# Inputs of the first batch reordered along the position chain, modulation as columns, and a reworked second FFN, in a fused adaLN block

### What does this kernel compute?

```
mod = (silu(c) @ wmod).reshape(2, 6, 1, 128)            # sa, ca, ga, sb, cb, gb; ga, gb pushed to |g| >= 0.25
h = layernorm(x) * (1 + ca) + sa
x = x + ga * attn(h);   h = layernorm(x) * (1 + cb) + sb;   x = x + gb * ffn(h)

attn: q, k, v = linear(h);  qp = h @ Wtq.T + btq        # two "position" numbers per token
      dist = |qp_i - qp_j|^2;  threshold = mean(dist) + 1.25 * std(dist)
      valid = (dist <= threshold) & causal, and forward_bias(qp_i - qp_j) != 0
      out = h + softmax(where(valid, q k / sqrt(128), -inf)) v Wo + bo + 0.1 * ((qp / |qp|) @ Wfq.T + bfq)
ffn:  scores = sigmoid(h @ router.T); best 4 of 16 experts out of the best 2 of 4 groups, weights normalized, * 2.5
      routed = sum_e w_e * (silu(h gate_e) * (h up_e)) down_e;  plus 2 shared experts of the same shape
```

### What was edited?

Start. ACT issues c, wmod and three matrices, SP the rest; x of batch 0 comes in four parts with a semaphore each, and x of batch 1 behind the first expert weights. The order of batch 0's inputs is written out by hand for each engine (`first`); statistics, roots and normalization go group by group; the first two of six modulation columns are made ahead of the others. Gates and terms are computed as columns (one number a partition, `tcol`, `modulation_columns`, `norm_columns`, `gates_and_terms`) and spread by a product of `ones` with twelve scaled identity matrices (`diag`, `spread_columns`). The features come ahead of most projections and all values; four of the eight remainders come in the attention's first three slots. Normalized x is kept (`xn` has 16 blocks), so that the base starts from it, in place, with seven instructions in three parts. POOL waits for the features before the first base, and splits one lot of weights at the start instead of two.

FFN. In batch 0 the gate is the scale of ACT's copy. In batch 1 it is multiplied into the down weights (five pieces; `down_piece` is up to four experts of `dx`), and the experts are added to x directly. The two shared experts add up in PSUM before one addition, `gp` holds four experts instead of three, and the last routing goes in twelve parts, one every fourth step. The hunks that carry this:

```diff
-HELD = 3
+HELD = 4
...
-BASE_AT = {first + every * n: (g, n) for g, first, every in ((1, 0, 1), (2, 6, 2), (3, 17, 3)) for n in range(5)}
+BASE_PARTS = 3
+BASE_AT = {first + every * n: (g, n) for g, first, every in ((1, 0, 1), (2, 8, 2), (3, 20, 2)) for n in range(BASE_PARTS)}
 THIRD = PIECE // 3
-WEIGHTS_AT = {first + n: (2 + lot, n) for lot, first in enumerate((8, 17)) for n in range(3)}
-ROOTS = 3 + CH
+WEIGHTS_AT = {first + n: (1 + lot, n) for lot, first in enumerate((3, 13, 25)) for n in range(3)}
+PROJECTIONS = (((0, 5), (4, 3), (5, 7), (1, 5), (6, 7), (2, 5), (7, 7), (3, 5)),
+               tuple((m, m % 2) for m in range(2 * CH)))
+LATE_PROJECTIONS = {0: (4, 5), 1: (6,), 2: (7,)}
+FINE = 2
-DOWN_HIGH_AT = CHUNKS_BEFORE[BLK] + 3
-DOWN_LOW_AT = DOWN_HIGH_AT + 1
-PART_EVERY = 1
-LATE_STEPS = 5 + PART_EVERY * ROUTE_PARTS
+DOWN_PIECE = PER
+DOWN_PIECES = -(-EX // DOWN_PIECE)
+DOWN_AT = CHUNKS_BEFORE[BLK] + 1
+ADDS = E + 1
+LATE_STEPS = 5 + ROUTE_PARTS
+SPREAD_PARTS = {6 + 4 * n: n for n in range(FINE * ROUTE_PARTS)}
+LATE_END = max(SPREAD_PARTS) + 1
...
-            sp.dma_start(x[:, 0:BLK, :], batch_view(hs)[:, 0:BLK, :]).then_inc(x_loaded, 16)
-            sp.dma_start(c2[:, :], cvec).then_inc(small_loaded, 16)
-            sp.dma_start(wm[:, :], wmod).then_inc(small_loaded, 16)
-            for dst, src in ((wq, Wq), (wk, Wk), (wv, Wv), (wo, Wo), (rw, router_w), (wtq, Wtq), (wfq, Wfq)):
-                sp.dma_start(dst[:, :], src).then_inc(small_loaded, 16)
+            for g in range(CH):
+                lot = slice(g * PER, (g + 1) * PER)
+                sp.dma_start(x[:, lot, :], batch_view(hs)[:, lot, :]).then_inc(x_loaded[g], 16)
+            for dst, src in ((wo, Wo), (wv, Wv), (rw, router_w)):
+                sp.dma_start(dst[:, :], src).then_inc(mats_loaded, 16)
+            sp.dma_start(wfq[:, :], Wfq).then_inc(cols_loaded, 16)
...
-                    chain.step(pool.tensor_tensor(share[:, :, :], own, spread_token(mv[:, lot, 0:1]), ALU.subtract))
-                    chain.settle()
-                    change(spread_token(rs[:, lot].unsqueeze(2)), ALU.mult)
-                if part_of == 1:
-                    change(spread(3), ALU.mult)
-                    change(spread(2), ALU.add)
-                if part_of in (2, 3):
-                    n = part_of - 2
-                    chain.step(add_to_x()); chain.settle()
-                    chain.step(pool.tensor_tensor(share[:, :, :], spread(n),
-                                                  spread_token(unit[:, lot, n:n + 1]), ALU.mult))
-                    chain.settle()
-                if part_of == 4:
-                    add_to_x().then_inc(base_ready, 1)
+                    chain.step(pool.tensor_tensor(held, held, spread(3), ALU.mult)); chain.settle()
+                    chain.step(pool.tensor_tensor(held, held, spread(2), ALU.add)); chain.settle()
+                else:
+                    n = part_of - 1
+                    chain.step(pool.tensor_tensor(held, spread(n), unit[:, lot, n:n + 1].broadcast_to([P, PER, P]),
+                                                  ALU.mult)); chain.settle()
+                if part_of == BASE_PARTS - 1:
+                    pool.tensor_tensor(own, own, held, ALU.add).then_inc(base_ready, 1)
...
+            def first():
+                for g in range(CH):
+                    norm_root(slice(g * PER, (g + 1) * PER), root(0, "norm", g))
+                for third in range(3):
+                    split(0, third)
+                power(runit[:, :], nrm[:, :], minus_half[:, :], root(0, "unit"))
+                power(sdv[:, :], var[:, :], half[:, :], root(0, "deviation"))
+                pool.wait_ge(feat_ready, 1)
+                for part_of in range(BASE_PARTS):
+                    base(0, 0, part_of)
...
-            act.wait_ge(small_loaded, 16 * SMALL)
+            act.dma_start(c2[:, :], cvec).then_inc(mod_loaded, 16)
+            act.dma_start(wm[:, :], wmod).then_inc(mod_loaded, 16)
+            for dst, src in ((wtq, Wtq), (wq, Wq), (wk, Wk)):
+                act.dma_start(dst[:, :], src).then_inc(mats_loaded, 16)
+            act.wait_ge(mod_loaded, 32)
...
+            def first():
+                act.wait_ge(set_dve, 2)
+                for g in range(CH):
+                    layer_norm(0, 0, g)
+                    if g:
+                        shift(0, 0, g - 1)
+                shift(0, 0, CH - 1)
+                act.activation(warm[:, :], md[:, 0, 0:1], ACT.Exp, scale=0.0)
+                for n, at in enumerate((7, 3, 6)):
+                    act.wait_ge(cols_made, n + 1)
+                    act.copy(spread_cols[:, :, :, :].rearrange("p b n d -> p (b n d)")[:, n * W:(n + 1) * W], bank[at][:, :])\
+                       .then_inc(cols_spread, 1)
+                project_high(0, 0)
+                project_high(0, 1)
+                copy_features(0, 0)
+                copy_features(0, 2)
+                project_high(0, 2)
+                for g in range(2):
+                    copy_spread(0, g)
+                project_high(0, 3)
+                value(0, 0)
+                for g in range(2, CH):
+                    copy_spread(0, g)
+                first_rises(0)
+                value(0, 1)
+                project_high(0, 4)
+                project_high(0, 5)
+                value(0, 2)
+                value(0, 3)
...
+            def first():
+                pe.wait_ge(consts_ready, 1)
+                turn_norm(0, 0, 0)
+                turn_norm(0, 0, 1)
+                pe.wait_ge(set_dve, 3)
+                mm(bank[4][:, 0:P], wv[:, :], wT[:, 2, :], start=True, stop=True)
+                mm(bank[4][:, P:P + 1], wT[:, 2, :], cols[:, 2:3], start=True, stop=True).then_inc(set_pe, 1)
+                token_positions(0, 0)
+                turn_norm(0, 0, 2)
+                token_positions(0, 1)
+                turn_norm(0, 0, 3)
+                token_positions(0, 2)
+                token_positions(0, 3)
+                sum_parts(0, 0)
+                pe.wait_ge(set_dve, 4)
+                spread_columns(0, 7)
+                spread_columns(1, 3)
+                sum_parts(0, 1)
+                spread_columns(2, 6)
+                project(0, 0)
+                pe.wait_ge(cols_spread, 2)
+                project(0, 1)
+                pe.wait_ge(feat_ready, 1)
+                for n in range(4):
+                    if n == 3:
+                        pe.wait_ge(cols_spread, 3)
+                    turn_features(0, n)
+                project(0, 2)
+                for m in range(2):
+                    pe.wait_ge(feat_copied[m], 2)
+                spread(0, 0)
+                spread(0, 1)
+                project(0, 3)
+                pe.wait_ge(set_dve, 5)
+                value(0, 0)
+                spread(0, 2)
+                spread(0, 3)
+                pe.wait_ge(q_ready, 2)
+                value(0, 1)
+                project(0, 4)
+                project(0, 5)
+                value(0, 2)
+                value(0, 3)
...
+                    if d % EX != E:
+                        if adds_before(d) >= 2:
+                            pe.wait_ge(expert_added, adds_before(d) - 1)
+                        both = (d - 1, d) if d % EX > E else (d,)
+                        for k in range(PER):
+                            for at in both:
+                                last = pair(down_bank(d)[:, k * P:(k + 1) * P],
+                                            [gp[:, (at - (NB - 1) * STEPS) % HELD, h, k * P:(k + 1) * P] for h in range(2)],
+                                            [half_of[:, at % EX, :] for half_of in (wd_high, wd_low)],
+                                            start=at == both[0], stop=at == d)
+                        last.then_inc(down_made, len(both))
                 if s < NB * STEPS and not (ends_chunk(s, 3) and smooth(s - 3)):
...
+            def first():
+                input_stats(0, 0)
+                input_stats(0, 1)
+                modulation_columns()
+                input_stats(0, 2)
+                norm_columns()
+                input_stats(0, 3)
+                weights()
+                gates_and_terms()
+                positions(0)
+                moments(0)
+                dve.wait_ge(consts_ready, 1)
+                variance(0)
+                project_low(0, 0)
+                threshold(0)
+                features()
+                unit_positions(0)
+                project_low(0, 1)
+                copy_features(0, 1)
+                copy_features(0, 3)
+                value_weights()
+                project_low(0, 2)
+                copy_spread(0, 0)
+                copy_spread(0, 1)
+                project_low(0, 3)
+                copy_spread(0, 2)
+                copy_spread(0, 3)
...
+                if b + 1 == NB:
+                    q = n - DOWN_AT
+                    if 0 <= q < DOWN_PIECES:
+                        lot, held = down_piece(q)
```

(44 more changed lines are left out.)

677 lines of the change are left out of this document (352 added, 325 removed).

### What does the profiler show before the change?

One profiled execution on the slowest core, in us unless ns is written; L12 is line 12 of the kernel. 1 busy time (PEld: TensorE's weight loads), 2 busy tenths in 40 slices (PEclk: granted clock), 3 DMA queues, 4 the chain that ended last, 5 costly groups with the idle time before them and its releaser, 6 DMA issues.

```text
span 654.2 us, 10977 instructions
## 1 busy us (share of the span) xinstructions
PE 566.1 (87%) x3524; PEld 340.9 (52%) x3524; DVE 506.1 (77%) x1448; ACT 362.7 (55%) x722; POOL 369.3 (56%) x349
## 2 busy tenths in 40 slices
PE   1867877888877799898989999899898699999995
PEld 1845345555653454454545555555464365656563
DVE  3387899998786788647776576757977989898987
ACT  0623666778642634447676767684446355555552
POOL 4559547855104552879976677744224265656563
PEclk9996699998987899999999999999999999999999
DMA  6601000000005321131112111121100000000000
GB/s 183 167 2 36 2 1 1 2 1 1 2 11 110 81 76 42 67 92 63 52 50 65 66 65 33 49 77 53 50 1 17 1 1 18 3 18 1 17 2 17
DMA packets 21840, 26.01 MB, mean 40 GB/s; under 512 B 2628, under 2 KB 11864, under 8 KB 21784
## 3 DMA queue, kind: packets, MB, share of 16 engines
q1 hardware_dynamic: 21784, 25.33, 13.7%
HBM read 23.09 MB, written 2.23 MB: 39 GB/s over the span
## 4 chain that ended last, share of the span: by engine, by line
PE 43%; DVE 34%; issue 9%; ACT 8%; POOL 3%; SPq 1%; DMA 1%; DVEq 0%; ACTq 0%; POOLq 0%
PE bank L1064 7%; PE bank L814 7%; PE bank L815 6%; PE bank L816 6%; DVE row L1333 5%; DVE stage L1547 4%; PE bank L963 4%; ACT stage L754 4%; DVE pen L1339 4%; DVE row L1344 3%; DVE ysb L1526 2%; PE bank L948 2%; PE bank L853 2%; PE bank L923 2%; PE bank L836 1%
## 5 line engine op out<-in xcount | busy, mean ns | idle before, releaser
L603 POOL TENSOR_TENSOR gp<-stage,gp 128x512 f16<-128x512 f32 x72 | 83.6, 1162 | 73.5 <-ACT gp L771 73.5
L589 POOL TENSOR_TENSOR sw<-hid,gp 128x512 f32<-128x512 f32 x64 | 81.9, 1280 | 73.3 <-DVE hid L1473 67.5
L754 ACT ACTIVATE stage<-bank 128x512 f32<-128x512 f32 x144 | 84.8, 589 | 23.3 <-PE bank L816 23.0
L1473 DVE SCALAR_TENSOR_TENSOR hid<-stage,bank 128x512 f32<-128x512 f32 x72 | 49.2, 684 | 58.1 <-ACT stage L754 57.6
L771 ACT CAST gp<-stage 128x512 f16<-128x512 f32 x72 | 44.5, 618 | 72.8 <-DVE stage L1547 72.8
L708 ACT COPY ptr<-bank 128x512 f32<-128x512 f32 (+2 forms) x80 | 41.5, 519 | 76.6 <-PE bank L948 75.9
L546 POOL TENSOR_TENSOR row<-row,dx 128x512 f32<-128x512 f32 (+3 forms) x48 | 55.2, 1154 | 47.3 <-ACT dx L651 47.1
L1064 PE MATMUL bank<-stage,wd 128*128 128x512 f32 x144 | 75.0, 603 | 5.3 <-DVE ysb L1478 5.3
L963 PE MATMUL bank<-v,ptr 128*128 128x128 f32 x544 | 75.9, 280 | 3.7 <-DVE x L1319 3.6
L963 PEld LDWEIGHTS bank<-v,ptr 128*128 128x128 f32 x544 | 69.5, 196 | 6.1 <-issue 4.8
L1526 DVE SCALAR_TENSOR_TENSOR ysb<-bank,comb,ysb 128x128 f32<-128x128 f32 x240 | 67.0, 341 | 0.1
(11 more groups left out here) (256 smaller groups left out, 1318.3 us busy)
## 6 DMA issues: line engine op xcount, KB each, us to landing
gp<-shares SPq DMA_DIRECT2D x64, 256.0 KB, 3.1
out_x<-x SPq DMA_DIRECT2D x8, 256.0 KB, 2.3
stage<-in_L_ffn_gate_w SPq DMA_DIRECT2D x1, 576.0 KB, 7.5
stage<-in_L_ffn_up_w SPq DMA_DIRECT2D x1, 576.0 KB, 4.3
stage<-in_L_ffn_gate_w SPq DMA_DIRECT2D x1, 448.0 KB, 7.1
stage<-in_L_ffn_up_w SPq DMA_DIRECT2D x1, 448.0 KB, 3.5
row<-in_L_wmod SPq DMA_DIRECT2D x1, 384.0 KB
stage<-in_L_ffn_sh_gate_w SPq DMA_DIRECT2D x1, 128.0 KB, 5.7
```

Source lines behind the costliest of these rows:

```text
L589: pool.tensor_tensor(sw[:, s % 2, :], hid[:, s % 2, :], wb[:, n % HELD_WEIGHTS, :], ALU.mult)\
L603: pool.tensor_tensor(gp[:, n % HELD, 1, :], act_g[:, s % 2, :], gp[:, n % HELD, 0, :], ALU.subtract)\
L754: act.activation(sg[:, s % 2, :], gate_bank(s)[:, :], func, scale=half_of / (H_UP * W_UP))\
```

### How fast was the old version?

| | us |
|---|---|
| median of 3 runs | 657.49 (657.36 to 658.61) |
| the profiled execution | 656.01 |
| its span, first to last instruction | 654.2 |
| TensorE busy | 566.1 (87%) |
| VectorE busy | 506.1 (77%) |
| POOL busy | 369.3 (56%) |
| ACT busy | 362.7 (55%) |
| mean granted TensorE clock | 0.96 of full |

### What did the forecast say?

Bound: no engine in the first 68.7 us (a chain of short steps), VectorE in batch 0's attention, TensorE in the first FFN. Terms sum to -25.6: 630.4 profiled, 631.9 against the median; forecast 631 us, range 622 to 639.

### What happened to the run time?

The kernel now needs 3.6% less time.

The changed kernel takes 634.53 us (median of 4 runs, 633.30 to 635.47); the kernel before took 657.51 beside it on the same chip (4 runs). The ratio is 0.9637, 95% interval 0.9613 to 0.966. The profiled execution took 633.30 us with a span of 631.6, against 656.01 and 654.20: 22.7 us less, where the sum said 25.6.

A forecast was written before the change was run, and what follows sets the result against it.

The forecast's parts named there:

- E: First FFN stretch: two of nine base instructions per group go (-2.5), the output's VectorE multiplication goes (-1.5): -4 us.
- A: Loads and norms at the start: first normalization at 10 instead of 18.73, positions 7 us earlier, 31.2 to 24.
- B: Start, positions to features: 26.1 us become 13, features at 37.
- the rival that made this rule the whole of A: Start gains half: loads no earlier, or second issuing engine saves 2 us, not 7 (total about 636); 641 us, chance 0.20.
- C: Features to first attention row: 11.4 us become 16, row at 53 instead of 68.7, -15.7 for the whole start.
- D: Attention of batch 0: two projection remainders of 0.75 us each still to do on VectorE, +1.5 us.
- the slower rival: Attention: POOL's split and base work holds up VectorE's 32 measuring instructions, total up to 665 us; chance 0.04.
- F: Down weights of batch 1: VectorE scales and subtracts five pieces, the first in slots full with routing, +2.5 us.
- G: Second FFN: chunk-end multiplications and the first chunk's routing stall go, spread routing pays +3 back, net -8.5 us.
- The end: After the second FFN: the two instructions between the last addition and the store go, -1.4 us.

The follow-up runs named there:

- the control: The changed kernel itself, unedited, run and profiled once more beside the kernel with three edits together: 631.66 us, ratio 0.9618 to the kernel before.
- the undone rework: The changed kernel with the second batch's FFN, including down weights and last routing, put back as it was before: 640.05 us, ratio 0.9746 to the kernel before.

### Why was the prediction right?

The time was 3.5 us from the forecast (634.5 against 631), inside the range. The mechanisms of the start and of the second FFN were the right ones; that of the first FFN (E) was not, and that the total came so near is in part luck, as the terms show.

**A and B, normalization 10, positions 24, features 37:** 9.88, 23.25 and 34.2. Of A's 8.0 the experiments show 6.2: x in parts (the positions come 4.1 later without them) and the second issuing engine (2.1 later without it); the rest is untested. On the second engine the Trainium skill ("DMA: Bandwidth & Descriptors", section "Issuing engines are not separate DMA queues") grants the issuing time alone; five issues took 2.1 us on SyncE, and 2.1 is what came back, so rule and run agree; the rival that made this rule the whole of A left out the parts. The DMA engines, called nearly idle in the prediction, are busy for 0.33 of the window from 8 to 10 in the earlier trace rows, and for 0.31 in the changed kernel. B took 10.9 instead of 13: the third spread and the projections were priced at the lower clock and ran at the higher (1.88 against 3.76).

**C, first row at 53:** 44.1. The features to the first row took 10 us, not 16. I counted the lower clock for most of it; it stood at 0.50 only from 34.6 to 38.0. But the projections 4 and 5 and the values then lay between this row and the first distances, so that pen 0 came at 47.8: -21.8 where A to C had said -15.7, 6.1 better. Here a term was missed in the good direction and the milestone was badly chosen: a measuring instruction needs no TensorE, the pen behind it does.

**D, +1.5:** +1.1 over the stretch: +2.3 from pen 0 to pen 4, for four remainders of 0.74, of which I had counted two, and 1.2 back by hid 0, for which I have no experiment. Measuring instructions have 319/842/1754 ns (min, median, max) for 318/830/1684 in the earlier trace rows; the slower rival had nothing behind it.

**E, -4:** this failed. Measured +3.0 from hid 0 to hid 60. The step said that two of nine base instructions show as gain, and the output's multiplication. For the base the sign was wrong: crowded into neighbouring slots its parts cost some 2 us (further apart they gain 2.3), which the forecast had only beside its bound of +1. The output gave next to nothing: TensorE waits 5.1 us in all for its addition, where it waited 5.3 for the multiplication before. The rest is the clock. From hid 0 to hid 60 the changed kernel has 20.5 us at the lower clock, the kernel before 13.7. Two kernels with identical instructions there, the one with the experts apart and the one with x in one transfer, have 10.2, and for them E would be -1.0 and -1.3. So some 4 of the 7 us missed lie in the dips and some 3 in the step itself. The dips differ between kernels whose starts are shifted; since the control repeated those of the first FFN, it isn't shown what places them.

**F, +2.5:** +2.5 by the undone rework, +3.0 by the ledger (hid 60 to act 4). **G, -8.5:** -7.5 and -7.9. Spread, the routing leaves 4.1 to pay where I wrote 4, and its first instruction takes 1.02 as priced; the first chunk's stall comes to 8.0 where I wrote 6.6. The gate's 1.3 a chunk is right too: with the routing bunched again the second and third chunks take 35.4 us each, for 36.7 before, and the parts of the routing make 36.5 and 37.9 of them. The merge of the shared experts, priced at 1, gives 0.4.

**The end, -1.4:** 0 in this execution, and -1.3 at the higher clock. The two instructions went. In five kernels whose last product ran at 1.00, the end took 7.82 us for 9.13 before; in the changed kernel it took 9.04, 1.2 more, with the clock at 0.51 over that product. The mechanism held, and the term lacked the clock.

Against the sum's -25.6, A to C are 6.1 and D 0.4 better, E 7.0, F 0.5, G 0.6 and the end 1.4 worse: +3.0, which is -22.6. Two misses of 6 to 7 us cancelled, which is luck, and the total is better than its parts.

### What carries over to other kernels?

Before a stall on one engine is priced as gain, test which engine paces the step: one addition less in a chunk gave 0.4 us in all where TensorE paced, and the two instructions behind the last expert their full price, where nothing else ran. What one profiled execution shows is to be set beside the granted clock of the same windows: the merge seemed to cost 1.4 us at the end, and spreading GpSimd's parts to gain nothing, and in both most of it was a dip. Small work that is to be spread through a steady loop belongs where the other engine's instruction is not under way: here right behind the product, not behind the additions (3.6 us of 148).

### What did the runs show of the hardware?

Unchanged work takes different times in different kernels. Of the 61 windows of 10 us from 30 us on, 14 have a granted clock below 1.00 in the changed kernel. The kernel with x in one transfer reached hid 4 of the first FFN 6.8 us later than the changed kernel and hid 24 only 2.4 later, in unchanged steps, with no dip at 250. A single dip of 3.4 us costs about 1.6 where TensorE paces (at 250 and 320), and nothing in the attention, where VectorE paces; nor does the one at 280, which the kernel with the scaling on GpSimd lacks: it stands at +0.6 both at hid 28 and at hid 36. A ledger between two kernels therefore carries up to 4.5 us that belong to no edit, as much as the smaller terms of the sum.

A VectorE instruction on 64 elements that meets GpSimd's subtraction ends with it: 508.22 to 509.24 in the changed kernel, the subtraction 508.00 to 509.16. Beside the next subtraction VectorE's four additions, which read a bank, took the usual 1.12 (506.03 to 507.15 in the kernel with the parts between):

```profile
508.00 1.16 POOL L634 TENSOR_TENSOR gp<-stage,gp 128x512 f16<-128x512 f32 x1 [0.81 <-ACT gp L850]
```

```profile
504.23 1.16 POOL L634 TENSOR_TENSOR gp<-stage,gp 128x512 f16<-128x512 f32 x1 [0.81 <-ACT gp L850]
506.20 1.16 POOL L634 TENSOR_TENSOR gp<-stage,gp 128x512 f16<-128x512 f32 x1 [0.81 <-ACT gp L850]
```

The part of the routing stands between these two, from 505.38 to 506.00. The Trainium skill ("SBUF — State Buffer", section "Who interferes with whom") has a rule for it: a VectorE instruction with two inputs in SBUF contends with a GpSimd instruction that reads SBUF, and one with at most one such input, outside the two-port modes, does not. The rows agree: both inputs of the routing's instruction lie in SBUF and it waits, the additions' first input lies in a bank and they don't. No run here moved an operand to test it.
